# Attention then top-2 experts: another order on the way to the experts, six row buffers, whole-tile scatters and gathers, sums shared by two engines

**Profile.** How to read it: one execution, slowest core, us unless ns; L and a number is a source line. 1 busy time by engine, 2 the same in 40 slices (tenths; PEclk the granted TensorE clock), 3 DMA queues, 4 the chain that set the end, 5 groups by cost and what they waited for, 6 DMA issues and landing times.

```text
span 420.4 us, 8132 instructions
## 1 busy us (share of the span) xinstructions
PE 383.6 (91%) x2273; PEld 331.5 (79%) x2273; DVE 310.5 (74%) x737; ACT 178.5 (42%) x312; POOL 277.3 (66%) x303
## 2 busy tenths in 40 slices
PE   1899989999999999999999696799899999999980
PEld 1788869879889889899788475688788888888870
DVE  4686887977779889698896994577576766676754
ACT  1375584463653553554453362453233223333310
POOL 3743949977386596596597650896986740577771
PEclk9899999999999999999999998899999999999996
DMA  6871569878879789688769956547764722233245
GB/s 209 304 276 51 170 222 326 268 202 269 263 222 301 242 245 322 219 258 268 216 215 339 372 171 209 209 140 245 276 248 150 274 87 74 88 92 90 69 128 177
DMA packets 54485, 89.43 MB, mean 213 GB/s; under 512 B 4658, under 2 KB 34810, under 8 KB 53420
## 3 DMA queue, kind: packets, MB, share of 16 engines
q1 hardware_dynamic: 43044, 75.33, 53.6%
q10 hardware_dynamic: 8776, 8.03, 5.9%
q0 software_dynamic: 2624, 5.56, 4.5%
HBM read 56.13 MB, written 32.77 MB: 211 GB/s over the span
## 4 chain that ended last, share of the span: by engine, by line
PE 64%; DVE 12%; DMA 9%; issue 7%; POOL 4%; POOLq 1%; ACT 1%; DVEq 1%; ACTq 0%
PE ps L997 25%; PE ps L1306 19%; PE ps L1201 6%; DMA xblk<-expert_rows 3%; DVE acc L1418 3%; PE ps L1203 3%; PE ps L1149 2%; PE ps L1340 2%; DMA expert_out<-ysum 2%; PE ps L1282 1%; DMA picked<-expert_out,ypos_i 1%; PE ps L1051 1%; DMA expert_rows<-xn_all,posi_all 1%; POOL picked L723 1%; POOLq L720 1%
## 5 line engine op out<-in xcount | busy, mean ns | idle before, releaser
L592 POOL TENSOR_TENSOR lo<-raw,hi 128x512 fp32r<-128x512 f32 x62 | 80.9, 1333 | 53.1 <-DVE acc L1418 48.7
L1306 PE MATMUL ps<-weights,bT_hi 128*128 x232 | 73.2, 397 | 0.0
L997 PE MATMUL ps<-hi,w1T_lo 128*128 128x512 f32 x128 | 53.1, 414 | 1.1 <-DVE w1T_lo L1359 1.0
L1306 PE MATMUL ps<-weights,bT_lo 128*128 x116 | 49.2, 425 | 2.1 <-DVE bT_lo L1359 2.1
L997 PE MATMUL ps<-hi,w1T_hi 128*128 128x512 f32 x128 | 50.7, 396 | 0.0
L1306 PEld LDWEIGHTS ps<-weights,bT_hi 128*128 128x128 f32 x232 | 44.5, 192 | 7.8
L997 PE MATMUL ps<-lo,w1T_hi 128*128 128x512 f32 x128 | 50.4, 394 | 0.0
L1201 PE MATMUL ps<-v,pT_hi 128*128 128x256 f32 (+3 forms) x242 | 44.8, 286 | 0.7 <-DVE pT_lo L1359 0.7
L1754 DVE TENSOR_TENSOR ps<-ps,bias 128x512 f32<-128x512 f32 x29 | 20.3, 699 | 32.6 <-PE ps L1306 25.2
L1418 DVE SCALAR_TENSOR_TENSOR acc<-raw,b1T,acc 128x512 f32<-128x512 f32 x48 | 42.0, 874 | 1.4
L1306 PE MATMUL ps<-weights,gT_hi 128*128 x232 | 42.7, 282 | 0.0
(11 more groups left out here) (226 smaller groups left out, 969.2 us busy)
## 6 DMA issues: line engine op xcount, KB each, us to landing
expert_rows<-zeros SPq DMA_DIRECT2D x11, 1024.0 KB, 10.4
raw<-in_L_ffn_wg SPq DMA_DIRECT2D x8, 1024.0 KB, 6.5
raw<-in_L_ffn_wv SPq DMA_DIRECT2D x8, 1024.0 KB, 7.4
products<-ring SPq DMA_DIRECT2D x28, 256.0 KB, 5.6
landed<-products SPq DMA_DIRECT2D x7, 1024.0 KB, 7.6
adj_sb<-in_adj SPq DMA_DIRECT2D x10, 677.0 KB
bias<-biases SPq DMA_DIRECT2D x8, 640.0 KB, 5.2
w1raw<-in_L_ffn_w SPq DMA_DIRECT2D x8, 512.0 KB, 5.3
```

The costliest lines, as they stand in the source:

```text
L592: G.tensor_tensor(lo[j % RAWS][:, k, :], raw[j % RAWS][:, k, :], r32(hi[j % HIS][:, k, :]), ALU.subtract).then_inc(m_lo, 1)
L997: last = nc.tensor.matmul(o, a, b, start=begins and n == 0, stop=ends and n == len(m) - 1)
L1306: last = nc.tensor.matmul(o, stationary[i][:, k, :], part(e, ats[j] + k * width, width), start=n == 0, stop=n == len(m) - 1)
```

**Starting point.**

- runs: 422.89, 426.29, 423.33 us (median 423.33)
- span of the profiled execution: 420.4 us
- PE busy: 383.6 us, 91%
- DVE busy: 310.5 us, 74%
- GpSimd (POOL) busy: 277.3 us, 66%
- ACT busy: 178.5 us, 42%
- PE matmul with bT_lo (L1306), mean of 116: 425 ns
- POOL tensor_tensor x<-x,picked (L710), mean of 11: 737 ns

**Task.**

```python
def _moe_forward(x, router_w, router_b, w1, b1, wg, bg, wv, bv, w2, b2):
    scores = xf @ router_w + router_b
    probs = jax.nn.softmax(scores, axis=-1)
    topk_p, topk_i = jax.lax.top_k(probs, K)
    gates = jnp.zeros((T, E), xf.dtype).at[jnp.arange(T)[:, None], topk_i].set(topk_p)
    h = jnp.einsum('td,edh->teh', xf, w1) + b1[None]
    gated = jax.nn.silu(jnp.einsum('teh,ehf->tef', h, wg) + bg[None]) * (jnp.einsum('teh,ehf->tef', h, wv) + bv[None])
    y = jnp.einsum('tef,efd->ted', gated, w2) + b2[None]
    out = jnp.einsum('ted,te->td', y, gates)
...
x = x + _L0_gnn_ref(_layernorm(x), adj, adj, ...)      # softmax(q k' * scale + 2 adj) v
x = x + _L0_ffn_ref(_layernorm(x)[None], ...)[0]
```

**Modification.** Six buffers take rows instead of four; the loads of blocks 1 to 5 are issued by SyncE ahead of the weights of expert 2, later ones at the head of a step on ScalarE. The last matrix's low part and its bias sums, which GpSimd and VectorE shared between the placings of tiles 8 to 10, are all on VectorE behind the last placing. The first block's rows are transposed three quarters into the last product and not ahead of it. The tables have fewer steps and a step waits only for the one it needs; the last ones and the gate weights move, the gate weights into block 0. A block's expert number is read once by each engine, a block ahead. Scatters and gathers take all 128 partitions of the last tile too (spare rows go to a place nobody reads). The last but one block's y goes to another bank. GpSimd fetches a gather's count ahead, weights with a tensor_tensor against a broadcast gate, adds each tile one gather later rather than three, and also adds the second choice of tiles 0 to 5; VectorE adds that of tiles 6 to 10. The result is stored in five parts rather than three. The diff is cut to its core:

```diff
-    ROWS, YSUMS = 4, 3
+    ROWS, YSUMS = 6, 3
...
+    BY_POOL = 6
...
+        def y_bank(b):
+            return BANK_G[b % 2] if b == BLOCKS - 2 else BANK_Y
...
+            store_product(2 * TILES + 7)
             sp.wait_ge(scattered, 16 * TOPK * TILES)
-            sp.dma_start(xblk[:, 0, :], xs[0:P, :]).then_inc(rows_in[0], 16)
-            store_product(2 * TILES + 7)
+            sp.dma_start(xblk[:, 0, :], xs[P:2 * P, :]).then_inc(rows_in[0], 16)
             sp.wait_ge(rows_done, 1)
-            for i in range(1, 3):
-                row = sp.value_load(at(block_row[0:1, :], i), min_val=0, max_val=E * REGION - P)
+            for i in range(1, ROWS):
+                row = sp.value_load(at(block_row[0:1, :], i), min_val=P, max_val=E * REGION)
                 sp.dma_start(xblk[:, i, :], xs[bass.ds(row, P), :]).then_inc(rows_in[i], 16)
             load_weights(2)
...
-            HALF = TILES // 2
-            for t in (0, HALF):
-                sp.wait_ge(added, t + HALF)
-                sp.dma_start(out[t * P:(t + HALF) * P, :].rearrange("(t p) d -> p t d", p=P), x1[:, t:t + HALF, :]
-                             ).then_inc(result_out, 16)
-            sp.wait_ge(added, TILES)
-            sp.dma_start(out[span(TILES - 1, LAST), :], x1[:LAST, TILES - 1, :]).then_inc(result_out, 16)
-            sp.wait_ge(result_out, 48)
+            sp.wait_ge(pool_added, BY_POOL // 2)
+            store_result(sp, 0, BY_POOL // 2)
+            sp.wait_ge(pool_added, BY_POOL)
+            store_result(sp, BY_POOL // 2, BY_POOL)
+            sp.wait_ge(added, TILES - 2 - BY_POOL)
+            store_result(sp, BY_POOL, TILES - 2)
+            sp.wait_ge(added, TILES - 1 - BY_POOL)
+            store_result(sp, TILES - 2, TILES - 1)
+            sp.wait_ge(result_out, 16 * 5)
...
-                n = width(t)
                 pool.wait_ge(rows_cleared, 16 * (t + 1))
                 pool.wait_ge(posi_done, t + 1)
                 for k in range(TOPK):
                     pool.indirect_dma_start(
-                        out=xs, out_offset=bass.IndirectOffsetOnAxis(ap=posi_all[:n, t, k:k + 1], axis=0),
-                        in_=xn2_all[:n, t, :], in_offset=None).then_inc(scattered, 16)
+                        out=xs, out_offset=bass.IndirectOffsetOnAxis(ap=posi_all[:, t, k:k + 1], axis=0),
+                        in_=xn2_all[:, t, :], in_offset=None).then_inc(scattered, 16)
 
             def x_rows(t):
                 w = width(t)
...
                     scatter(s - 4)
             count_tile(TILES - 3)
 
-            pool.wait_ge(m_hi, MATS)
-            pool.wait_ge(acc_done, KH * (MATS - 1) + 2)
-            for k in range(2):
-                chunk_lo(MATS - 1, k)
...
-            for k in range(TOPK):
-                for t in range(TILES):
-                    if k == 0 and t >= 3:
-                        add_first(t - 3)
-                    if k == 1 and t < 3:
-                        add_first(TILES - 3 + t)
-                    n = width(t)
-                    done = pool.value_load(needs[0:1, k, t:t + 1], min_val=1, max_val=BLOCKS)
-                    pool.wait_ge(y_out, 16 * done)
-                    pool.sem_inc(pool_passed)
-                    pool.indirect_dma_start(
-                        out=picked[:n, t, k, :], out_offset=None, in_=ys,
-                        in_offset=bass.IndirectOffsetOnAxis(ap=ypos_i[:n, t, k:k + 1], axis=0)
-                    ).then_inc(gathered[t][k], 16)
+            def blocks_needed(k, t):
+                return pool.value_load(needs[0:1, k, t:t + 1], min_val=1, max_val=BLOCKS)
+
+            order = [(k, t) for k in range(TOPK) for t in range(TILES)]
+            summed = [(0, t) for t in range(TILES)] + [(1, t) for t in range(BY_POOL)]
+
+            def add_choice(k, t):
+                n = width(t)
+                pool.wait_ge(gathered[t][k], 16)
+                G.tensor_tensor(picked[:n, t, k, :], picked[:n, t, k, :],
+                                gates[:n, k, t:t + 1].broadcast_to([n, D]), ALU.mult).then_inc(weighted, 1)
+                pool.wait_ge(weighted, summed.index((k, t)) + 1)
+                if k == 1:
+                    pool.wait_ge(part_added, t + 1)
+                G.tensor_tensor(x1[:n, t, :], x1[:n, t, :], picked[:n, t, k, :], ALU.add
+                                ).then_inc((part_added, pool_added)[k], 1)
+
+            done = blocks_needed(*order[0])
+            for i, (k, t) in enumerate(order):
+                pool.wait_ge(y_out, 16 * done)
+                pool.sem_inc(pool_passed)
+                pool.indirect_dma_start(
+                    out=picked[:, t, k, :], out_offset=None, in_=ys,
+                    in_offset=bass.IndirectOffsetOnAxis(ap=ypos_i[:, t, k:k + 1], axis=0)
+                ).then_inc(gathered[t][k], 16)
+                if i + 1 < len(order):
+                    done = blocks_needed(*order[i + 1])
+                if 0 < i <= TILES + BY_POOL // 2:
+                    add_choice(*order[i - 1])
+            for t in range(BY_POOL // 2, BY_POOL):
+                add_choice(1, t)
...
             matrix_hi(MATS - 1)
+            keep_bias_row(LATE, MIX)
             xn2T_part(TILES - 1)
-            keep_bias_row(LATE, MIX)
             w1_hi(LATE // 2 + 1, LATE % 2, COMB)
             keep_product(2 * LATE)
-            sum_hi(MATS - 1)
             keep_product(2 * LATE + 1)
             down_hi(0)
             keep_bias_row(LATE + 1, MIX)
             slot_hi(1)
+            sum_hi(MATS - 1)
             keep_product(2 * LATE + 2)
             down_hi(1)
             keep_product(2 * LATE + 3)
-            act.wait_ge(gate_in, 1)
-            nc.scalar.activation(gate_e[:, :, :], gate_e[:, :, :], ACT.Exp).then_inc(gate_exp, 1)
...
             def load_rows(b):
-                if b >= ROWS:
-                    act.wait_ge(bT_mm, b - ROWS + 1)
-                row = act.value_load(at(block_row[0:1, :], b), min_val=0, max_val=E * REGION - P)
+                act.wait_ge(bT_mm, b - ROWS + 1)
+                row = act.value_load(at(block_row[0:1, :], b), min_val=P, max_val=E * REGION)
                 act.dma_start(xblk[:, b % ROWS, :], xs[bass.ds(row, P), :]).then_inc(rows_in[b % ROWS], 16)
...
             keep_bias_row(LATE + 2, MIX)
             rows_hi(0)
             keep_product(2 * MATS - 1)
+            act.wait_ge(gate_step, 1)
+            nc.scalar.activation(gate_e[:, :, :], gate_e[:, :, :], ACT.Exp).then_inc(gate_step, 1)
 
             act.wait_ge(ys_cleared, 16 * CLEARS)
+            act.wait_ge(rows_done, 1)
             act.wait_ge(scattered, 16 * TOPK * TILES)
...
             def experts(s):
+                if s + ROWS < BLOCKS:
+                    load_rows(s + ROWS)
...
                     if b > 0:
                         act.wait_ge(y_out, 16 * b)
                     act.dma_start(ys[span(b, P), :], ysum[:, b % YSUMS, :]).then_inc(y_out, 16)
-                if s + 3 < BLOCKS:
-                    load_rows(s + 3)
...
             for s in range(BLOCKS + 3):
                 experts(s)
+            act.wait_ge(added, TILES - BY_POOL)
+            act.dma_start(out[span(TILES - 1, LAST), :], x1[:LAST, TILES - 1, :]).then_inc(result_out, 16)
...
+            multiply(LATE, 0, range(KH // 2))
             turn_xn2(TILES - 1)
-            multiply(LATE, 0, range(KH // 2))
+            multiply(LATE, 0, range(KH // 2, KH))
             route(TILES - 1)
-            multiply(LATE, 0, range(KH // 2, KH))
...
             sum_bias(LATE + 2, MIX)
+            pe.wait_ge(prod_done, 2 * LATE + 2)
+            multiply(LATE + 2, 1, range(KH - 1))
             turn_rows(0)
-            pe.wait_ge(prod_done, 2 * LATE + 2)
-            multiply(LATE + 2, 1)
+            multiply(LATE + 2, 1, range(KH - 1, KH))
...
                     against(ps[:, BANK_G[s % 2], :], bT[s % 2], e_gu, (AT_HI, AT_LO), H, KD).then_inc(g_mm, 1)
+                    load_expert(s + 1)
...
                     pe.wait_ge(gT_lo, b + 1)
-                    if b > 0:
+                    if 0 < b < BLOCKS - 2:
                         pe.wait_ge(y_sum, b)
-                    against(ps[:, BANK_Y, 0:D], gT[b % 2], e_y, (AT_HI2, AT_LO2), D, KH).then_inc(y_mm, 1)
-            pe.wait_ge(experts_set, 2)
+                    elif b == BLOCKS - 2:
+                        pe.wait_ge(silu_done, BLOCKS - 1)
+                    elif b == BLOCKS - 1:
+                        pe.wait_ge(y_sum, b - 1)
+                    against(ps[:, y_bank(b), 0:D], gT[b % 2], e_y, (AT_HI2, AT_LO2), D, KH).then_inc(y_mm, 1)
             for s in range(BLOCKS + 2):
                 experts(s)
...
             place_rest(TILES - 4)
-            gather_bias(MATS - 1, range(KH // 2))
...
             w1_rest(LATE // 2 + 1, LATE % 2, COMB)
-            gather_bias(MATS - 1, (2,))
...
                             ).then_inc(chosen_done, 1)
             place_tile(TILES - 2)
-            gather_bias(MATS - 1, (3,))
```

(138 more changed lines are left out.)

87 lines of the change are left out of this document (33 added, 54 removed).

**Forecast.** TensorE was taken to bound the kernel nearly everywhere, with gains only at its few stops and in the tail behind its last matmul. The terms 3 + 1.5 + 1 + 4.5 + 3 = 13 us gave 410.3 us, range 402 to 418.

**After the run.** The kernel now needs 3.2% less time.

The changed kernel takes 408.59 us, median of four runs (407.82 to 410.74), against 423.11 us for the kernel before in the same comparison: ratio 0.968, 95% interval 0.964 to 0.973. Ratios in this document compare fast runs alone and leave out slow ones, which run some per cent longer at a lower granted clock; the profiled run of experiment B is such a slow one. The profiled execution has a span of 406.8 us; before it was 420.4 us. The first fence is the page of the changed kernel, the same lines as were shown of before.

What follows compares the result with a forecast made beforehand.

Steps and rivals of the forecast that it cites:

- The clock: Matmuls behind a TensorE stop: run at the lower clock, 0.63 us against a mean of 425 ns, another 1 us or more per stop.
- The placings: Ahead of the first block: part of the 1.64 us wait for a count and of similar short ones goes, 1.5 us.
- The first rows: TensorE's 3.27 us wait before the first block goes: scatters some 3 us earlier, transposition behind most of a product.
- The first blocks: TensorE's 2.15 us wait for VectorE's tables and gate weights goes, with about 1.5 us of slow clock.
- The later blocks: With six row buffers the 1.28 us wait goes too; counted with the first blocks, together 4.5 us.
- The tail: Behind TensorE's last matmul: earlier sums and fewer fetches bring gathers forward, fewer sums per engine behind the last block; 3 us.
- The way to the other side: Expert 1's weights, late low parts and GpSimd's end sums give 428 us; chance of slower by over 1% 0.04.

Runs made afterwards that it cites:

- experiment B: The changed kernel with the first block's rows transposed ahead of the last product again and their load ahead of a product's store; median 412.29 us, ratio 0.972.

**Why the prediction was right, and where not.**

I predicted 410.3 us (402 to 418) from a sum of 13 us; the kernel takes 408.6 us, 14.5 us less than before. The time and the range were right. Compared step by step, three terms were mis-sized and one had another cause, and the errors offset each other.

**Main cause.** TensorE stopped several times around the first expert block, each time for another engine, and the change takes these stops away. From the transposition of the last part of w1 to block 3 its stops of over 0.5 us add up to 9.6 us before (1.31, 1.22, 1.64, 3.27 and 2.15) and to 0.6 us in the changed kernel. Behind the two longest it also ran its next matmuls at the lower clock (granted 0.50 for 2.5 us each). Counted from that common event to block 3, it needs 43.4 us instead of 54.8 us: 11.4 us of the 13.6 us between the spans.

**The clock: right for the long stops only.** The prediction let every stop cost another 1 us or more in slow matmuls. The granted clock was 0.50 to 0.64 behind stops of 2.69 to 3.47 us, 0.50 behind the 2.15 us stop of before and 0.60 behind one of 2.05 us, but 1.00 behind the stops of 1.22 to 1.64 us before, and also 1.00 behind stops of 2.07 and 1.98 us in the kernel with the tables' waits put back.

**The placings: right, and larger than said.** I took 1.5 us for the stops ahead of TensorE's matmul on the last counts (of the rows that each expert gets). With the bias sums put back between the placings and two low parts put back on GpSimd, the kernel took 413.5 us instead of 408.6, and the 4.1 us gained in this stage were lost again. VectorE's pair of 128x8 operations then takes 3.27 us (0.36 us otherwise) and TensorE stands 2.92 us behind it.

**The first rows: right in size, wrong in cause.** The prediction said that the scatters come 3 us earlier because the placings do, and that the transposition hides behind most of a product; so the wait of 3.27 us goes. The scatters did come earlier by the clock, 243.6 us instead of 248.5 for the last. But the same placings bring TensorE forward too, and that was left out. Counted from TensorE's matmul on the last counts, the last scatter leaves 6.1 us behind it before, 4.6 us in the changed kernel, 5.1 us with late placings again, and 5.4 us in three other kernels with early ones: of the 3 us, at most 1.5 us are left, and no effect of the placings shows. Late placings, with the transposition kept late, gave TensorE no wait for the rows. The place of the transposition showed 0.8 us in one trace, and nothing in the kernel with placings, transposition, tables and buffers put back (13.5 us up to block 0, 13.7 in the changed kernel). What had made most of the stop was the last tile's scatter of 74 rows: it took 5.32 us to land, and 3.16, 3.31 and 3.97 us in three kernels where it takes 128. I had given whole tiles no price at all. Put alone into the kernel before, they cut the stop from 3.27 to 0.81 us and the stage by 3.9 us. The reverse was not run: a kernel with the other parts and a last tile of 74 rows would show whether those would have been enough without it.

**The first blocks: right.** 2.15 us and its slow matmuls, together about 3.6 us, were forecast; 3.0 us came. (With the 1.28 us for later rows these terms add up to 4.9 us, where the prediction carried 4.5.) This part is needed for the one before: whole tiles alone changed the kernel by 0.4% only (0.992 to 1.000), and the next stop, for VectorE's tables, grew from 2.15 to 3.47 us. With the tables' waits and places alone put back the kernel took 414.9 us, of which 1.4 us lie in the first blocks. Why placings, transposition, tables and buffers put back together cost less (6.5 us) than the placings and the tables alone added up (4.9 and 6.3 us) is not separated further; single mid-block stops of some 2 us come and go between kernels.

**The later blocks: more came than forecast, and the part of the buffers stays open.** I took the 1.28 us wait for rows and gave it to the six buffers; 2.6 us came. Before, TensorE waited twice for rows in this stage, 1.28 and 0.41 us, and in the changed kernel not at all: 1.7 of the 2.6 us. The other 0.9 us is longer busy time (122.5 against 121.6 us) at a granted clock of 1.00 in both, and is not explained. Nor is it shown that the buffers removed the waits. A kernel with four buffers, whose loads are issued at the head of a step as in the changed one, had no wait for rows either; the kernel before with whole tiles, four buffers and the old place of the loads, had 1.16 and 0.55 us. Four buffers alone were not tried. Two kernels with six buffers stopped in this stage for 2 us, because ScalarE's queue stood behind the store of a y (5.7 and 5.8 us idle until the release).

**The tail: the step that failed.** I took 3 us. The stage with the last but one y's own bank gives 1.6 us, and the stage behind the last matmul became 1.2 us longer: 0.3 us in all. The gathers were to come forward and did not: the last is issued 2.1 us behind the last matmul, before it was 1.2 us. Its rows are used 3.1 us after its issue instead of 5.6. VectorE is done at 400.3 us, but GpSimd makes six operations behind its last gather until 402.3 us, and SyncE's stores of VectorE's tiles stand in its queue behind those. Taking four tiles from GpSimd did not help (409.6 us): then VectorE has nine sums in a row, 4.5 us, and is done earlier, but the store of the last tile's 74 rows moves behind 896 KB of other stores and runs alone for over 2 us at the end. I priced the sums behind the last gather, and not the stores behind the last sum.

**The way to the other side**, a stop of 3 us for expert 1's weights, products held back by their late low parts and 9 us of GpSimd's sums at the end, did not come: GpSimd has split expert 1's product weights by 263.56 us, TensorE's longest stop in the blocks is 0.48 us, and the stage behind the last matmul is 1.2 us longer, not 9 us.

**What was luck.** The placings gave 2.6 us more than their term and the later blocks 1.3 us more; the tail gave 2.7 us less and the first blocks some 0.6 us less. And the whole tiles, which had no term, did what the earlier scatters were priced for. That the sum of 13 us came so near to 14.5 us is in part these errors cancelling.

**What to carry to other kernels.**

Cut the spans at common events before reading a cause into them: it showed that a kernel with placings, transposition, tables and buffers restored stayed fast up to the first block, where these were expected to cost most, and so pointed at a part that had no price. Two stops in a row are one problem: taking 2.5 us off the first alone made the second 1.3 us longer. And a queue is part of a price: a load, a copy or a store waits for what stands ahead of it on its engine, so follow the tail up to the last store's landing, and not up to the last sum.

**What the runs showed of the hardware.**

**A partial tile is slow to move.** The four indirect transfers of the last tile (two scatters, two gathers) cost 512 packets more with 74 partitions than with 128, by the page's queue lines of before and after:

```profile
q0 software_dynamic: 2624, 5.56, 4.5%
```

```profile
q0 software_dynamic: 2112, 5.77, 4.6%
```

The whole queue has 2624 packets before and 2112 after, so 512 fewer, though 0.2 MB more are moved. If transfers of one kind have the same number, then at 2112 / 44 = 48 packets for each of the 44 whole-tile transfers, the four partial ones had (2624 - 40 * 48) / 4 = 176 each. The store of the result's last tile still has 74 rows; this is the DMA view of the changed kernel from 401 to 403 us, when it runs alone (packets, MB, share of 16 engines):

```profile
DMA packets 72, 0.07 MB, mean 36 GB/s; under 512 B 1, under 2 KB 72, under 8 KB 72
...
q10 hardware_dynamic: 72, 0.07, 12.3%
```

A share of 12.3% of 16 engines is as much as two engines at full work. The Trainium skill, page "DMA: Bandwidth & Descriptors", section "Why a DMA increments its semaphore by 16 and not by 1", says that a transfer uses the largest number of engines up to 16 that divides the outermost dimension of both its sides; for 74 rows that is 2, for 128 it is 16, and the trace agrees for this store. For the scatters no row here counts the engines. Before, while the last one stands nearly alone from 252.0 to 253.7 us, its queue has 46 packets and 10.3% of 16 engines; its landing, 5.32 us against 3.16, 3.31 and 3.97 us with 128 partitions, goes the same way, and so does that of the last gather, 5.59 us before and 3.1 us in the changed kernel.

**VectorE waited for GpSimd on a tiny operation.** The 128x8 pair took 3.32 us before and 3.27 us with the placings back, each time ending just behind GpSimd's two tensor_tensor operations of 2.5 us together, and 0.36 us where GpSimd did none. With the placings back one of the pair takes 3.14 us of it and starts 0.6 us ahead of them, while GpSimd ends the issue of a scatter and a short sum. The Trainium skill, page "SBUF — State Buffer", section "Who interferes with whom", says that the two engines share a pair of ports as an exclusive lock, and that a tensor_scalar in a fast mode can contend for it, where the one that comes second blocks for the other's whole instruction. The traces agree with the blocking, but here it lasted over at least two GpSimd instructions, and no run here shows which mode was in use.
